# Writing out the loops of a token mixer and of SyncE's expert program, and loading register values one step ahead

## The edit

`pipelined` gets a switch, `written_out`, that puts all turns down as plain instructions with constants for the pair number. The mixer uses it on all five engines. In `experts`, SyncE's loop of eight blocks becomes plain instructions for 80 positions. Its row numbers for block n + 1 are read behind the row loads of block n, its word of the next turn behind the last copy of the turn; TensorE's word for the next turn is read two steps ahead of that turn (`p % TURN == TURN - 2`) and taken into use at the turn's start (`turn_over`). All of these loads lose `min_val` and `max_val`. The other engines' programs in `experts` and all of `agent_attention` stay.

```diff
-def pipelined(eng, steps, depth, unroll, work):
+def pipelined(eng, steps, depth, unroll, work, written_out=False):
...
+    if written_out:
+        for m in range(steps + depth - 1):
+            body(m, m)
+        return
...
-            pipelined(sp, PAIRS, 2, 2, [(0, residuals)])
+            pipelined(sp, PAIRS, 2, 2, [(0, residuals)], written_out=True)
...
-            def load(n, slot, rounds):
-
-                need(sp, r_out[slot], 32 * rounds)
-                for half in range(2):
-                    row = sp.value_load(ffn["first_i"][0:1, half, at(n)], min_val=0, max_val=G * REGION)
-                    sp.dma_start(xg[:, slot, half], rows_dram[bass.ds(row, UNIT)]).then_inc(x_in[slot], 16)
+            def rows_of(n):
+
+                return [sp.value_load(ffn["first_i"][0:1, half, n:n + 1]) for half in range(2)]
...
-            with sp.Fori(1, BLOCKS // SLOTS) as m:
-                eight(m, 0, SLOTS, SLOTS)
...
+            coming, word = rows_of(0), second_words(0)
+            for n in range(BLOCKS + LEAD):
+                if n < BLOCKS:
+                    slot, here = n % SLOTS, coming
+                    need(sp, r_out[slot], 32 * (n // SLOTS))
+                    for half in range(2):
+                        row = here[half]
+                        sp.dma_start(xg[:, slot, half], rows_dram[bass.ds(row, UNIT)]).then_inc(x_in[slot], 16)
+                    if n + 1 < BLOCKS:
+                        coming = rows_of(n + 1)
+                for u in range(2 if n >= LEAD else 0):
+                    k = 2 * (n - LEAD) + u
+                    turn = (k + 2) // TURN
+                    digit = k - TURN * turn + BEHIND
+                    e = (word // 8 ** (digit + 1 - 2 * (digit % 2))) % 8
+                    need(sp, s.y_psum, k - TURN + 1)
+                    sp.dma_start(fed[:, k % TURN:k % TURN + 1], ffn["weights"][:, bass.ds(e, 1)]).then_inc(fed_in[k % TURN], 16)
+                    if (k + 3) // TURN > turn:
+                        word = second_words(turn + 1)
...
-                word = pe.value_load(ffn["word_i"][0:1, 0, m:m + 1] if isinstance(m, int) else ffn["word_i"][0:1, 0, bass.ds(m, 1)],
-                                     min_val=0, max_val=64 ** 5 - 1)
-                now[:] = [(word // 8 ** (n + 1 - 2 * (n % 2))) % 8 for n in range(10)]
+                coming[:] = [pe.value_load(ffn["word_i"][0:1, 0, m:m + 1])]
+
+            def turn_over():
+
+                now[:] = [(coming[0] // 8 ** (n + 1 - 2 * (n % 2))) % 8 for n in range(10)]
...
+            look_up(0)
             for p in range(2 * BLOCKS + 4):
                 if p % TURN == 0:
-                    look_up(p // TURN)
+                    turn_over()
+                if p % TURN == TURN - 2 and p // TURN + 1 < WORDS:
+                    look_up(p // TURN + 1)
```

More of the change, by code:

```diff
@@ L824, in _ @@
                 (0, ring_power), (3, rows_ready), (3, send, 0), (3, send, 1), (0, biases_low), (1, power),
-            ])
+            ], written_out=True)
             pool.wait_ge(s.rows_out, SENT * PAIRS)
@@ L1306, in _ @@
         def _(sp):
-            at = lambda n: slice(n, n + 1) if isinstance(n, int) else bass.ds(n, 1)
-            def load(n, slot, rounds):
-                need(sp, r_out[slot], 32 * rounds)
-                for half in range(2):
-                    row = sp.value_load(ffn["first_i"][0:1, half, at(n)], min_val=0, max_val=G * REGION)
-                    sp.dma_start(xg[:, slot, half], rows_dram[bass.ds(row, UNIT)]).then_inc(x_in[slot], 16)
-            def second_words(turn):
-                return sp.value_load(ffn["word_i"][0:1, 1, at(turn)], min_val=0, max_val=64 ** 5 - 1)
@@ L1321, in second_weights @@
[L1321 to L1340, removed]
@@ L1341, in _ @@
-            eight(0, 0, SLOTS, SLOTS)
-            with sp.Fori(1, BLOCKS // SLOTS) as m:
-                eight(m, 0, SLOTS, SLOTS)
-            for m in range(BLOCKS // SLOTS, -(-(BLOCKS + LEAD) // SLOTS)):
-                eight(m, 0, min(SLOTS, BLOCKS + LEAD - SLOTS * m), BLOCKS - SLOTS * m)
+            def rows_of(n):
+                return [sp.value_load(ffn["first_i"][0:1, half, n:n + 1]) for half in range(2)]
+            def second_words(turn):
+                return sp.value_load(ffn["word_i"][0:1, 1, turn:turn + 1])
@@ L1375, in _ @@
             pe.wait_ge(s.set_v, 1)
-            now = []
+            now, coming = [], []
             def look_up(m):
-                word = pe.value_load(ffn["word_i"][0:1, 0, m:m + 1] if isinstance(m, int) else ffn["word_i"][0:1, 0, bass.ds(m, 1)],
-                                     min_val=0, max_val=64 ** 5 - 1)
-                now[:] = [(word // 8 ** (n + 1 - 2 * (n % 2))) % 8 for n in range(10)]
+                coming[:] = [pe.value_load(ffn["word_i"][0:1, 0, m:m + 1])]
+            def turn_over():
+                now[:] = [(coming[0] // 8 ** (n + 1 - 2 * (n % 2))) % 8 for n in range(10)]
             def xT(k, n, j, slot, rounds):
```

## The computation

```python
x = x + _L0_conv_ref(_gn(x), ...)                 # attention among 16 agents, 5 masks
t = _to_tokens(x)                                 # 32 batches x 512 tokens x 128 channels
t = t + _L1_attn_ref(_ln_t(t), ...)               # linear attention: KV sum, then Q @ KV
...
logits = x @ router_w + router_b                  # E = 8 experts
top_w, sel = jax.lax.top_k(logits, TOP_K)         # TOP_K = 2, softmax of the two
...
gu = x @ Wgu + bgu                                # 128 -> 2 * 256
gate, up = jnp.split(gu, 2, axis=-1)
act = (up + 1.0) * quick_gelu(gate)
out = act @ Wd + bd                               # 256 -> 128
acc + out * w_e[:, None]                          # only the two picked experts have w_e > 0
```

## The kernel as it stood

| what | us |
|---|---|
| median of 3 runs | 1164.15 |
| lowest and highest of them | 1156.54, 1166.43 |
| the profiled execution, its own time | 1155.15 |
| its span, first to last instruction | 1153.3 |
| TensorE busy in the span | 977.3 |
| VectorE busy | 837.6 |
| ScalarE busy | 669.9 |
| GpSimd busy | 551.9 |

### One profiled run, no edit

The page is one execution under the profiler, slowest core; times in us unless marked ns, Lnnn a source line. Parts: engine busy times, 40 slices in busy tenths (PEclk is TensorE's granted clock), DMA queues, the critical chain, the costliest instruction groups (busy, mean ns, idle before and its releaser), DMA issues. The chain is left out here.

```text
span 1153.3 us, 41735 instructions
## 1 busy us (share of the span) xinstructions
PE 977.3 (85%) x14086; PEld 825.0 (72%) x14086; DVE 837.6 (73%) x2058; ACT 669.9 (58%) x1348; POOL 551.9 (48%) x588
## 2 busy tenths in 40 slices
PE   4799999899996788878888785179999999999995
PEld 3478877777775346666666664079898989889995
DVE  4687777677775246778787786358888888888885
ACT  1276666575661345666766663066676666666663
POOL 0327464647475712556556565414444444444444
PEclk9899999999999677899999997589999999999998
DMA  8011000001100200111121121556666666666661
GB/s 324 20 39 39 30 31 27 29 26 36 45 3 7 105 18 26 50 59 58 60 65 54 60 66 55 100 201 229 232 229 236 225 218 223 227 232 230 229 220 66
DMA packets 87673, 127.68 MB, mean 111 GB/s; under 512 B 12436, under 2 KB 53555, under 8 KB 87533
## 3 DMA queue, kind: packets, MB, share of 16 engines
q1 hardware_dynamic: 75116, 107.08, 26.8%
q0 software_dynamic: 9120, 17.15, 4.8%
q10 hardware_dynamic: 3298, 1.37, 0.8%
HBM read 31.61 MB, written 20.91 MB: 46 GB/s over the span
## 5 line engine op out<-in xcount | busy, mean ns | idle before, releaser
L1360 POOL DMA_INDIRECT out<-e_y,e_xg x156 | 155.6, 998 | 66.1 <-issue 66.1
L1413 PE MATMUL e_ps<-e_xt,weights 128*128 128x128 f16 x624 | 137.7, 221 | 25.6 <-DMA e_fed<-weights 16.5
L254 POOL TENSOR_SCALAR vm<-v,early 128x512 f32<-128x512 f32 x96 | 148.7, 1566 | 0.0
L820 POOL DMA_INDIRECT rows<-m_rows,m_place x128 | 126.9, 992 | 44.2 <-issue 44.2
L1415 PE MATMUL e_ps<-e_xt,weights 128*128 128x128 f16 x624 | 137.7, 221 | 0.0
L1414 PE MATMUL e_ps<-e_xt,weights 128*128 128x128 f16 x624 | 137.2, 220 | 0.0
L1413 PE MATMUL e_ps<-e_xt,e_fed 128*128 128x128 f16 x624 | 137.1, 220 | 0.0
L1414 PE MATMUL e_ps<-e_xt,e_fed 128*128 128x128 f16 x624 | 137.1, 220 | 0.0
L1415 PE MATMUL e_ps<-e_xt,e_fed 128*128 128x128 f16 x624 | 137.1, 220 | 0.0
L1494 DVE SCALAR_TENSOR_TENSOR e_hid<-e_ps,e_act 128x512 f32<-128x512 f32 x156 | 107.0, 686 | 27.9 <-ACT e_act L1479 16.1
L1500 DVE SCALAR_TENSOR_TENSOR e_hid_hl<-e_hid,e_hid_hl 128x512 f16<-128x512 f32 x156 | 108.1, 693 | 16.9 <-ACT e_hid_hl L1473 16.1
(11 more groups left out here) (262 smaller groups left out, 3098.0 us busy)
## 6 DMA issues: line engine op xcount, KB each, us to landing
e_fed<-weights SPq DMA_DIRECT2D x156, 416.0 KB
e_xg<-rows SPq DMA_DIRECT2D x156, 66.5 KB
resid<-in_x SPq DMA_DIRECT2D x8, 1024.0 KB, 14.2
xb<-in_x SPq DMA_DIRECT2D x32, 256.0 KB, 2.6
m_rows<-resid SPq DMA_DIRECT2D x32, 256.0 KB, 2.7
out<-e_y,e_xg POOLq DMA_INDIRECT x156, 3.3
m_w_f<-in_L_ffn_gate_up_proj SPq DMA_DIRECT2D x1, 2048.0 KB, 8.3
rows<-m_rows,m_place POOLq DMA_INDIRECT x128
```

The source lines that it names most:

```text
L254: ins = g.tensor_scalar(vm[:, u, :, n, :], full, pair_of[:, n:n + 1], None, ALU.mult)
L820: g.indirect_dma_start(rows_dram, bass.IndirectOffsetOnAxis(ap=place[:, slot, j:j + 1], axis=0), rows[:, slot, j, :], None).then_inc(s.row ...
L1360: nc.gpsimd.indirect_dma_start(out_rows, bass.IndirectOffsetOnAxis(ap=who, axis=0), y[:, slot, i, :], None, bounds_check=B * TOK - 1, oob_ ...
L1413: t.matmul(o, hi, x2[0], start=True, stop=False)
```

## A guess before measuring

SyncE with TensorE's stops at turns was taken to bound the experts, a VectorE-TensorE ring the mixer. Gains of 14.0 and 7.5 us, 21.5 in all, gave 1133.6 from 1155.15; with 1.4 added 1135, range 1128 to 1141 (with rivals 1120 to 1149).

## Timing with the edit

Faster: a run takes 2.7% less time than it did.

The changed kernel takes 1128.53 us in the median of four runs (1126.93 to 1131.5), the kernel before 1161.52 in four runs of the same chip (1156.54 to 1166.43). The ratio is 0.9726, with a 95% interval of 0.9695 to 0.9757. The profiled execution took 1129.39 us, 25.8 less than the one of before.

The account below looks back on a forecast made before the run.

Parts of the forecast that it names:

- SyncE sets the pace of the experts with TensorE's stops: Experts: SyncE needs 4.80 us a block, 3.9 after the change; then 11.4 us of waits for copied weights go.
- Rival (d): Experts: two loads back to back take longer, SyncE stays on the path and only checks go: 1144 us, chance 0.07.
- I take 0.55: Experts, TensorE's word: each load at a turn still costs 0.55 us, 10.4 us for 19 turns.
- which is the load less 0.08: Experts, TensorE at a turn: without check, queued matmuls cover 0.08 us of the load; the rest is lost, 0.23 at 1046 us.
- The removed check: Experts, TensorE's word: without check, assertion and their spaces, the loss at 1046 us falls from 0.52 to 0.23 us.
- The small gaps: Experts: 6.7 us of small, spread waits stay, so the pace between gaps is 4.62 us a round.
- A standing sequencer: Experts: TensorE's sequencer stands until a load's value is there, so reading two steps ahead brings nothing by itself.
- rival (a): Experts: a load costs nothing when its value isn't needed yet; 10.4 us more gain, 1125 us, chance 0.2.
- The mixer: Mixer written out: register instructions leave the ring of VectorE and TensorE; 2.6, 2.0, 1.1 and 1.7 us, sum 7.5.
- Rival (c): Mixer gives nothing, because ScalarE's or GpSimd's part closes the ring once VectorE is faster: 1142 us, chance 0.08.
- Rival (b): Experts: the next engine in line (VectorE, with ScalarE) holds the pace; experts give 4 us, total 1145 us, chance 0.12.
- Rival (e): Written-out code is fetched late, 2.7 us a stop in the mixer; sixteen stops give 1177 us, chance 0.03.

Follow-up runs that it names:

- sp_only: Kernel before with only SyncE's new program in the experts; TensorE's word read and the mixer as before: 1140.68 us, ratio 0.9858 to the kernel before.
- m_only: Kernel before with only the mixer's five programs written out, the experts as before: 1140.64 us, ratio 0.9851 to the kernel before.
- pe_only: Kernel before with only TensorE's early word without checks; SyncE and the mixer loop as before: 1157.29 us, ratio 0.9995 to the kernel before.
- at_turn: Changed kernel with TensorE's word read at the turn's start, still without check, instead of two steps ahead: 1125.39 us, ratio 0.9712 to the kernel before.
- checked: Changed kernel with the check of TensorE's word put back, still read two steps ahead: 1130.39 us, ratio 0.9766 to the kernel before.
- all_out: Changed kernel with the agent attention and ScalarE's, VectorE's and GpSimd's experts loops written out too: 1122.11 us, ratio 0.9687 to the kernel before.

## Review

### Why the prediction was right or wrong

It said 1135 us, 1128 to 1141 for the forecast's own case. 1128.53 lies 0.5 us inside that range, less than the runs of one kernel differ, so that it lies inside is luck. The direction, SyncE's part and the pair's time in the mixer held. The size was 4.3 us off where the sum is compared with the profiled execution (1133.6 against 1129.39): the experts gave 19.8 us in place of 14.0, the mixer 6.0 in place of 7.5.

- **SyncE sets the pace of the experts with TensorE's stops** held: sp_only, m_only and pe_only are three sides of it. SyncE "then waits for `y_psum`": 51 times. "The 11.4 us go": no wait for copied weights is left. The start was 1.2, measured 1.0 (1.1 in sp_only). Rival (d) is out.
- **The step that was mis-sized is "I take 0.55" for the load at a turn, 10.4 us for 19.** The gaps that are left make 7.1 us. By one and the same count 25.0 - 7.1 = 17.9 us went, in place of 12.8. I took a load's time from the rows of before as its property; it was that of the moment at which it fell behind a copy, and the change of SyncE's program, not of TensorE's, moved the copies. The median load of 0.307 was in the rows of before as the least of 19 (0.297) and at 1046 us (0.309).
- **The step that failed is "which is the load less 0.08".** The gap at 946 us loses 0.34 with a load of 0.301, at_turn's 0.40 with one of 0.301, and over the changed kernel's loads of 0.30 to 0.33 the loss goes from nothing to 0.45. What is covered isn't a constant: it depends on how far the sequencer is ahead of the array when the load begins (0.41 to 0.46 us at 18 of the loads, 0.93 at 759.17 us), and on the instructions behind the load, which need that lead as well.
- **The removed check** was put at 0.29 a turn (0.52 to 0.23); checked has 0.28, some 0.26 without its longer loads.
- **The small gaps, "I leave them"**, gave 0.9 us: (374.1 - 25.0) / 76 = 4.59 us a round before, (355.3 - 7.1) / 76 = 4.58 after. The prediction's 4.62 held 1.8 us of longer gaps that its 23 left out, 1.2 of them at 826.5 us, where `inner` waits for ScalarE:

```profile
PE e_ps L1413 <- ACT e_xt L1466: 1.0, 1, 1.0
```

- **A standing sequencer** was the choice against rival (a), and at_turn shows it. Rival (a)'s 1125 us is near the result for another reason: loads got short, not free. The Trainium skill's figure for such a load (Runtime: NRT & Kernel Launch, Instruction fetch mechanics), about 200 ns, gave an estimate of 22 us for the experts. They gave 19.8. That page speaks of loads from HBM, and here the word lies in SBUF. The trace has 0.26 to 0.30 for a load that nothing slows, above that figure, and 0.7 for one 0.9 to 2.2 us behind a copy.
- **The mixer**, 7.5 us from four lines. The spaces closed as put: 0.11 at L1154, 0.165 at L1061, 0.09 at L1194 and 0.07 at L1149 (L1154 and L1149 twice a pair), 0.62 a pair, and the trace has 0.64 a pair outside the two disturbed ones (17.83 to 17.20). The twelve pairs gave 9.0, of which 7.7 is that. The other 1.3 goes with two stretches of before in which TensorE was granted 0.50 (545.7 to 549.1 and 689.1 to 692.5 us); both are at 1.00 after. All four kernels with the mixer's loop have 6.8 us at 0.50 in these twelve pairs, and all ten with it written out have none. Ahead of the pairs and behind them 3.0 us were lost, so that the net of this execution is 6.0; the others have 8 to 11. Rival (c) is out.
- **Rival (b)**, the next engine in line, is out: TensorE went to 99% of the stretch and nothing took SyncE's place.
- **Rival (e)**, late code, is out: the page has 124 fetches on q8 in place of 115 and 39 on its second instruction queue, q14, in place of 24, and no engine of the mixer stands for "issue" longer than before. The Trainium skill's rule that fetching is sequential and runs ahead (same section) agrees with that, and all_out, with still more code written out, is faster yet.
- **The 1.4 us** added for the spread of the runs had the wrong sign: after's median lies 0.9 below its profiled execution. Its four runs span 4.6 us and those of before beside them 9.9. Kernels without late weights spanned 1.7 to 4.6, pe_only with them 6.7, but m_only with them 3.5, so the reason stays open.

### What to carry to other kernels

Where one engine's own instructions set the pace, count what it does per round and compare it with the next engine's pace; its waits tell nothing, for it has none. The gain of removing something elsewhere shows only after that engine is off the path (TensorE's half: 1 us with SyncE late, 6 without). Before moving a register load ahead of its use, find out whether the sequencer stands at it. If so, what counts is how many there are, their checks, their place between other traffic, and how far the sequencer is ahead of its engine there. And a duration with a spread of 0.30 to 0.92 is not a constant to multiply: look at what happens around the long ones.

### What the runs showed of the hardware

- A load of a register from SBUF took 0.30 us on TensorE when it started over 2.5 us behind the issue of a 416 KB copy (82 of 82 under 0.5), and 0.70 in the median at 0.9 to 2.2 us (66 of 69 over 0.5). The limits were read from the same loads, and the cause isn't shown. SyncE's own, set directly behind its copies, took 0.739 in place of 0.272.
- TensorE's sequencer stands at such a load though no later instruction needs the value for two steps: in all fourteen traces its next instruction starts only when the load has ended. Between two groups of matmuls a load of 0.30 to 0.33 us cost 0.18 to 0.45 us in the changed kernel and at_turn. It cost 0.16 in the middle of an `inner`, and nothing at 759.17 us, where the sequencer was 0.93 us ahead.
- The bounds check of a load cost 0.28 us a time on TensorE's path (5.4 us for 19), nearly as much as a short load itself.
- In VectorE's loop, a vector instruction whose wait lay on a register instruction ahead of it stood idle for 0.127 to 0.20 us. Written out, with a constant on the instruction itself, the same lines stand 0.03 to 0.04.
